# Two cross attentions without their hardware loop, with products in parts and a centring matrix in the norms

### What does this kernel compute?

```python
# four layers, each: x = norm(x + self_attention(x)); x = norm(x + cross(x)); x = norm(x + ffn(x))
def _layernorm(x, axis=-1, eps=1e-05):
    m = jnp.mean(x, axis=axis, keepdims=True)
    v = jnp.var(x, axis=axis, keepdims=True)
    return (x - m) / jnp.sqrt(v + eps)

# x (8, 100, 128), ctx_1024 (8, 1444, 128), 16 heads of 8; layer 0 with mask and biases,
# layer 3 without, its scores times 8 ** -0.5
Q = _split_heads(srcQ @ Wq + bq)
K = _split_heads(srcK @ Wk + bk)
V = _split_heads(srcV @ Wv + bv)
scores = jnp.einsum('bhqd,bhkd->bhqk', Q, K)
...   # keys that the mask excludes take no part; softmax over 1444 keys; times V; output projection
```

### What does the change do?

In `x0` and `x3` the eight batches are written out, with no hardware loop. A batch's operand halves for two batches on are fetched once the transposed scores of its heads 0 to 7 (0 to 15) are done, where before it was the products; the transfers' order changes, also ahead of the first batch. Each product of four heads with the values is done in four parts, one behind each of the next four heads' scores. ScalarE reads keys, values and maxima out of PSUM (the masked values stay on VectorE), GpSimd splits the maxima, multiplies the masked keys by their mask and prepares the mask of a later batch. In all 14 norms a matrix (identity minus 1/128) gives the centred rows in one matrix product, and ScalarE's table for the logarithm is loaded at the norm's start. Some further table loads of ScalarE are moved forward in other stages.

```diff
@@ -174,6 +174,8 @@
...
+        centring = w("sel64")[:, 0:128]
         def half(a, h):
...
@@ -195,21 +197,22 @@
...
                 if c == 0 and h == 0:
-                    pe.wait_ge(sem("consts"), 2)
-                pe.matmul(PS[:, 6 + h, 0:HALF], mean_w[:, :], half(R, h), start=True, stop=True) \
-                    .then_inc(sem("ln_mean"), 1)
+                    pe.wait_ge(sem("consts"), 3)
+                pe.matmul(PS[:, 6 + h, 0:HALF], centring, half(R, h), start=True, stop=True) \
+                    .then_inc(sem("ln_centred"), 1)
             for h in range(2):
                 pe.wait_ge(sem("ln_square"), 2 * c + h + 1)
-                pe.matmul(PS[:, 6 + h, 0:HALF], mean_w[:, :], half(SQ, h), start=True, stop=True) \
+                pe.matmul(PS[:, 4 + h, 0:HALF], mean_w[:, :], half(SQ, h), start=True, stop=True) \
                     .then_inc(sem("ln_var"), 1)
...
         def norm_act(act, c):
+            act.preload_act_table(ACT.Ln)
             for h in range(2):
                 act.wait_ge(sem("ln_centred"), 2 * c + h + 1)
-                act.activation(half(SQ, h), half(R, h), ACT.Square).then_inc(sem("ln_square"), 1)
+                act.activation(half(SQ, h), PS[:, 6 + h, 0:HALF], ACT.Square).then_inc(sem("ln_square"), 1)
             for h in range(2):
                 act.wait_ge(sem("ln_var"), 2 * c + h + 1)
-                act.activation(half(SQ, h), PS[:, 6 + h, 0:HALF], ACT.Ln, bias=epsc[:, :]).then_inc(sem("ln_log"), 1)
+                act.activation(half(SQ, h), PS[:, 4 + h, 0:HALF], ACT.Ln, bias=epsc[:, :]).then_inc(sem("ln_log"), 1)
             for h in range(2):
...
@@ -221,16 +224,12 @@
...
             for h in range(2):
-                dve.wait_ge(sem("ln_mean"), 2 * c + h + 1)
-                dve.tensor_tensor(half(R, h), half(R, h), PS[:, 6 + h, 0:HALF], ALU.subtract) \
-                    .then_inc(sem("ln_centred"), 1)
-            for h in range(2):
                 dve.wait_ge(sem("ln_rstd"), 2 * c + h + 1)
                 if affine is None:
-                    dve.tensor_tensor(half(dst, h), half(R, h), half(SQ, h), ALU.mult).then_inc(sem("ln_out"), 1)
+                    dve.tensor_tensor(half(dst, h), half(SQ, h), PS[:, 6 + h, 0:HALF], ALU.mult).then_inc(sem("ln_out"), 1)
                 else:
                     gain, shift = affine
-                    dve.scalar_tensor_tensor(half(dst, h), half(R, h), gain, half(SQ, h), ALU.mult, ALU.mult) \
+                    dve.scalar_tensor_tensor(half(dst, h), half(SQ, h), gain, PS[:, 6 + h, 0:HALF], ALU.mult, ALU.mult) \
                         .then_inc(sem("ln_scaled"), 1)
...
@@ -282,6 +281,11 @@
...
+        def written_out(body):
+            for k in range(NB):
+                body(Step(k), k + 1 < NB, k + 2 < NB)
...
@@ -579,11 +583,15 @@
...
         q_parts = nc.dram_tensor("q_parts", (3, 128, NB * 2 * S), BF16, kind="Internal").ap()
+        def splits(batch, masked):
+            return 3 * batch + (max(0, batch - 2) if masked else 0)
         def cross_sync(sp, L, c, masked):
...
                 k = b.buf(ahead)
-                sync_wait(sp, *at(L, "split", b.n(3, 3 * ahead + 3)))
+                sync_wait(sp, *at(L, "split", splits(b.k + ahead + 1, masked)))
                 sp.dma_start(k_parts[k].rearrange("c p n -> p c n"), CB["kp"]).then_inc(of(L, "kw"), 16)
...
@@ -619,7 +627,7 @@
...
                     if ahead == 3:
-                        sync_wait(sp, *at(L, "kf", b.n(PIECES_OF_STEP, BEFORE + PIECES_OF_STEP)))
+                        sync_wait(sp, *at(L, "split", splits(b.k + 2, masked) + 1))
                     elif ahead:
...
@@ -639,39 +647,37 @@
...
             mask(zero, 1)
-            for ahead in range(2):
-                keys_in(zero, ahead)
-                for half_ in range(2):
-                    if ahead:
-                        sp.wait_ge(*at(L, "scores", 24 * half_ + 1))
-                    operand(zero, ahead, half_)
+            keys_in(zero, 0)
+            for half_ in range(2):
+                operand(zero, 0, half_)
+            keys_in(zero, 1)
+            sp.wait_ge(*at(L, "scores", 1))
+            operand(zero, 1, 0)
             sp.wait_ge(*at(L, "k", 9))
...
             maxima(zero, 0, 0)
+            sp.wait_ge(*at(L, "scores", 25))
+            operand(zero, 1, 1)
             def body(b):
-                n = 0 if b.i is not None else b.k
+                if b.k and b.k + 1 < NB:
+                    sync_wait(sp, *at(L, "t", b.n(3 * H)))
+                    operand(Step(b.k - 1), 2, 1)
                 maxima(b, 0, 1)
-                if n + 2 < NB:
+                if b.k + 2 < NB:
                     keys_in(b, 2)
-                if n + 1 < NB:
+                    sync_wait(sp, *at(L, "t", b.n(3 * H, 3 * (H // 2))))
+                    operand(b, 2, 0)
+                if b.k + 1 < NB:
                     maxima(b, 1, 0)
-                if n + 2 < NB:
-                    sync_wait(sp, *at(L, "pv", b.n(4, 2 + 2)))
-                    operand(b, 2, 0)
-                if n + 3 < NB:
+                if b.k + 3 < NB:
                     sync_wait(sp, *at(L, "k", b.n(PIECES_OF_STEP, BEFORE + PIECES_OF_STEP)))
...
                     mask(b, 3)
-                if n + 2 < NB:
-                    sync_wait(sp, *at(L, "pv", b.n(4, 2 + 4)))
-                    operand(b, 2, 1)
-            with sp.Fori(0, 2) as i:
-                for k in range(2):
-                    body(Step(k, i))
-            for k in range(4, NB):
+            for k in range(NB):
                 body(Step(k))
...
@@ -729,18 +735,20 @@
...
-            def product(b, g):
-                pe.wait_ge(*at(L, "exp", b.n(4 * H, 4 * (4 * g + 4))))
-                if g == 0:
+            def product(b, g, part):
+                if part == 0:
+                    pe.wait_ge(*at(L, "exp", b.n(4 * H, 4 * (4 * g + 4))))
+                if g == 0 and part == 0:
                     pe.wait_ge(*at(L, "o", b.n(1, 1)))
-                for t, (t0, m) in enumerate(KT_TILES):
+                for t, (t0, m) in list(enumerate(KT_TILES))[3 * part:3 * part + 3]:
                     for q in range(4):
...
                                        start=(t == 0), stop=(t == NT - 1))
-                mm.then_inc(of(L, "pv"), 1)
+                if part == 3:
+                    mm.then_inc(of(L, "pv"), 1)
...
@@ -779,10 +787,15 @@
...
                             values(b, 1, n(h - 5), h - 10)
-                    if h % 4 == 3:
-                        product(b, h // 4)
-            steps(pe, body)
+                    if h >= 3:
+                        product(b, (h - 3) // 4, (h - 3) % 4)
+                    elif b.k:
+                        product(Step(b.k - 1), 3, h + 1)
+                if not following:
+                    for part in range(1, 4):
+                        product(b, 3, part)
+            written_out(body)
             pe.wait_ge(*at(L, "o", 1 + NB))
...
@@ -797,28 +810,64 @@
...
             zero = Step(0)
+            chain, links = of(L, "mlink"), 4
+            def mask(b, ahead):
+                k = b.buf(ahead)
+                pool.wait_ge(*at(L, "mask", b.n(16, 16 * ahead + 16)))
+                pool.tensor_scalar(CB["m01"], CB["mask"].bitcast(I32), 0.0, 0.0, ALU.is_equal, ALU.is_equal).then_inc(of(L, "m01"), 1)
+                pool.wait_ge(*at(L, "op1", b.n(208, 208 * (ahead - 1))))
+                pool.wait_ge(*at(L, "m01", b.n(1, ahead + 1)))
+                pool.tensor_scalar(CB["mrow"][k][0:2], CB["m01"][0:2], 0.0, wcol("maskab", 0)[0:2], ALU.is_equal, ALU.mult) \
+                    .then_inc(of(L, "mrow"), 1)
...
-                n = lambda j: b.n(3, 3 * ahead + j)
+                n = splits(b.k + ahead, masked)
+                if masked and ahead == 2:
+                    pool.wait_ge(*at(L, "kf", b.piece(3) + 1))
+                    pool.tensor_tensor(CB["kf"], CB["kf"], CB["m01"], ALU.mult).then_inc(of(L, "split"), 1)
+                    n += 1
                 pool.wait_ge(*at(L, "split_act", b.n(3, 3 * ahead + 3)))
                 pool.tensor_tensor(CB["kf"], CB["kf"], CB["kp"][:, 0, :], ALU.subtract).then_inc(of(L, "split"), 1)
-                pool_wait(pool, *at(L, "split", n(1)))
+                pool_wait(pool, *at(L, "split", n + 1))
                 pool.tensor_copy(CB["kp"][:, 1, :], CB["kf"]).then_inc(of(L, "split"), 1)
-                pool.wait_ge(*at(L, "split", n(2)))
+                pool.wait_ge(*at(L, "split", n + 2))
                 pool.tensor_tensor(CB["kp"][:, 2, :], CB["kf"], CB["kp"][:, 1, :], ALU.subtract).then_inc(of(L, "split"), 1)
+            def split_maxima(b, ahead, n, j):
+                pool.wait_ge(*at(L, "kf", n + 1))
+                mc, neg = CB["mc"][j][0:8], CB["neg"][0:8]
+                base = 2 * ahead + j
+                done = lambda m: pool.wait_ge(*at(L, "mlink", b.n(2 * links, base * links + m)))
+                pool.tensor_copy(mc[:, 0, :], neg).then_inc(chain, 1)
```

(96 more changed lines are left out.)

### What does the profiler show before the change?

The page is one execution under the profiler, slowest core; times in us unless marked ns, Lnnn a source line. Parts: engine busy times, 40 slices in busy tenths (PEclk is TensorE's granted clock), DMA queues, the critical chain, the costliest instruction groups (busy, mean ns, idle before and its releaser), DMA issues. The chain is left out here.

```text
span 3188.6 us, 48725 instructions
## 1 busy us (share of the span) xinstructions
PE 2442.6 (77%) x18012; PEld 1565.8 (49%) x18012; DVE 1964.0 (62%) x3446; ACT 1193.6 (37%) x2004; POOL 841.2 (26%) x581
## 2 busy tenths in 40 slices
PE   6568878875669666798998999999853347898978
PEld 5326556632238454455554555556432224565743
DVE  6656667437842362576766766766448846666728
ACT  2214334633222233453445445533221112443555
POOL 2001001001410122175457435545511000010003
PEclk7658879975579877899999999998976656898979
DMA  1173545130001000000000000000000035545210
GB/s 69 47 121 81 103 83 97 18 124 0 0 19 60 9 0 26 17 16 23 7 17 7 16 23 7 7 14 7 1 37 0 0 68 85 99 81 89 48 69 37
DMA packets 53138, 130.06 MB, mean 41 GB/s; under 512 B 23684, under 2 KB 23684, under 8 KB 51644
## 3 DMA queue, kind: packets, MB, share of 16 engines
q1 hardware_dynamic: 52924, 127.16, 17.9%
HBM read 105.45 MB, written 20.69 MB: 40 GB/s over the span
## 5 line engine op out<-in xcount | busy, mean ns | idle before, releaser
L2462 POOL TENSOR_TENSOR arena<-arena,weights 120x800 f32<-120x800 f32 (+2 forms) x202 | 396.1, 2000 | 350.9 <-ACT weights L2090 350.9
L848 ACT ACTIVATE weights<-ps 120x400 f32<-120x400 f32 (+1 forms) x768 | 328.9, 509 | 390.5 <-PE ps L728 390.2
L1908 PE MATMUL ps<-arena 128*120 128x400 f32 (+2 forms) x832 | 322.6, 511 | 44.3 <-DVE arena L2276 34.5
L715 PE MATMUL ps<-arena 98*100 98x512 bf16 (+3 forms) x768 | 283.6, 438 | 68.9 <-issue 22.0
L1920 PE MATMUL ps<-arena 120*128 120x400 f32 (+2 forms) x832 | 315.9, 504 | 8.7 <-ACT arena L2100 8.7
L2276 DVE SCALAR_TENSOR_TENSOR arena<-ps,arena 120x800 f32<-120x800 f32 (+2 forms) x208 | 217.2, 1046 | 139.6 <-issue 113.8
L925 DVE TENSOR_REDUCE squares<-ps 100x1 f32<-100x512 f32 (+1 forms) x384 | 225.1, 650 | 121.5 <-PE ps L715 112.6
L728 PE MATMUL ps<-arena 101*120 101x100 bf16 (+1 forms) x3072 | 246.7, 232 | 55.7 <-ACT weights L848 29.6
L728 PEld LDWEIGHTS ps<-arena 101*120 101x120 bf16 (+1 forms) x3072 | 233.1, 147 | 96.2 <-ACT weights L848 42.9
L925 DVE TENSOR_REDUCE residual<-ps 100x1 f32<-100x512 f32 (+1 forms) x384 | 223.7, 649 | 54.8 <-PE ps L715 52.5
L805 POOL TENSOR_TENSOR arena<-arena 128x1444 f32<-128x1444 f32 x14 | 40.9, 2925 | 814.8 <-ACT arena L830 814.8
(11 more groups left out here) (364 smaller groups left out, 3879.8 us busy)
## 6 DMA issues: line engine op xcount, KB each, us to landing
arena<-k_parts SPq DMA_DIRECT2D x192, 180.5 KB
arena<-ctx_in SPq DMA_DIRECT2D x24, 722.0 KB, 6.8
k_parts<-arena SPq DMA_DIRECT2D x16, 1083.0 KB, 4.3
arena<-stages_in SPq DMA_DIRECT2D x18, 512.0 KB, 4.0
arena<-mask_in SPq DMA_DIRECT2D x8, 722.0 KB, 10.2
weights<-ctx_in SPq DMA_DIRECT2D x8, 722.0 KB
weights<-packed_in SPq DMA_DIRECT2D x1, 4826.0 KB, 21.5
arena<-q_parts SPq DMA_DIRECT2D x192, 25.0 KB
```

Of the source, the lines that this page charges most:

```text
L715: pe.matmul(PSF[0:S, CHUNK * first + c0:CHUNK * first + c0 + m], CB["qq"][k][0:phase1, h // 2, (h % 2) * S:(h % 2 + 1) * S], CB["kk"][k][0 ...
L848: act.activation(pt[0:rows, 4 * g:4 * g + 4, :].rearrange("p t s -> p (t s)"), PS[0:rows, 3 + g, 0:4 * S], ACT.Exp).then_inc(of(L, "exp"), ...
L1908: mm = pe.matmul(PS[0:XROWS[t], k + a, c:c + UB2], yt[b % 2][:, XCOL[t]:XCOL[t] + XROWS[t]], B2["u"][:, int(t == LAT), a * UB2:(a + 1) * U ...
L2462: pool.tensor_tensor(a, a, B2["big"][0:XROWS[t]], ALU.subtract).then_inc(sem("x2_sub"), 1)
```

### What were the times without the change?

| | |
|---|---|
| median of 3 runs | 3185.04 us (3181.64 to 3185.57) |
| profiled execution: its own time, its span | 3190.35 us, 3188.6 us |
| TensorE (PE) busy | 2442.6 us, 77% |
| VectorE (DVE) busy | 1964.0 us, 62% |
| ScalarE (ACT) busy | 1193.6 us, 37% |
| GpSimd (POOL) busy | 841.2 us, 26% |
| mean granted TensorE clock | 0.834 |

### What was predicted before the run?

The prediction saw no single engine as the limit all the time, with every engine waiting for TensorE in the cross attentions. Gains of 48 + 45 + 16 + 26 + 5 = 140 us gave 3045 us, range 2995 to 3110.

### Did it help?

Run time went down by 3.7%.

| | before | after |
|---|---|---|
| median | 3185.14 us | 3066.57 us (3057.34 to 3077.21, 4 runs) |
| ratio, 95% interval | | 0.9631 (0.9595 to 0.9668) |
| profiled execution: own time, span | 3190.35, 3188.6 us | 3072.08, 3070.0 us |
| masked cross attention, from norm to norm | 515.8 us | 472.2 us |
| last cross attention, from norm to norm | 488.8 us | 434.5 us |

The kernel is 3.7% faster. The two stages give 43.6 and 54.3 us of the 118.6 us by which the span fell. Stages are measured from the start of the last multiplication of one norm to that of the next. The page of the kernel after, its first part: busy us, share of the span, instructions.

A forecast was written before the change was run, and what follows sets the result against it.

The forecast's parts named there:

- the loop: Both cross attentions: a hardware loop turn costs 12 us; two turns in each of two stages give 48 us.
- the first maxima: Start of both cross attentions: one operand half less ahead of the small transfer saves 8 us each, 16 in all.
- the batches: Cross attentions: a batch without a turn falls from 47 to 50 us to 42 to 46; 45 us over twelve.
- the norms: Fourteen norms: each loses a 0.57 us subtraction and hides a 1.28 us table load, 26 us in all.
- late transfers as a danger: Masked stage: operand transfers start later, ahead of the small transfer of maxima; may cost a few us a batch.
- the way to the other side: Late transfers stop TensorE 15 us in each of seven batches of both stages, clock drops: 210 us lost, 3255 us.
- The reason that the prediction gave: Masked stage: a 2.9 us GpSimd multiplication and a ScalarE copy in the key split make operand transfers start later.
- the small transfer of maxima: Masked stage: operand transfers, some 10 us long, stand ahead of it; may cost a few us a batch.
- other table loads: Table loads outside the norms' logarithm, moved forward, give 5 us.

### Why was the prediction right?

The main cause of the gain is the hardware loop that was written out: alone in the kernel before it gave a ratio of 0.9845, 49 us of the 118.6 (49 is by the timed ratio; by the stages of the traces 50.8). What was left untaken is nearly as large as the whole gain. Late operand halves still hold TensorE at each batch's end, and without their fetches the kernel took 91 us less than after.

The prediction was 140 us, in four terms, and 3045 us; 118.6 us and 3066.57 us were measured. The terms for the loop and for the first maxima held, those for the batches and for the norms came out at about half.

1. *The loop: 12 us a turn, two turns in each of two stages, 48 us.* Held: 49 us timed. Measured from one small instruction of TensorE that stands at the same point of every batch, the batch's mark, the four turns cost 13.1, 12.0, 12.4 and 11.8 us. At a turn TensorE stood 3.02 and 7.48 us with nothing shown to wait for, and ran at a clock of 0.50 to 0.67 behind it. The Trainium skill, "Advanced Engine Details and Errata", section "Control Flow Timing", gives an unconditional branch about 51 ns; by that rule four turns would cost nothing, and the measurement decides against such a use of it. Why a turn costs microseconds was not isolated.

2. *A batch falls from 47 to 50 us to 42 to 46, 45 us in all.* This step missed. With the loop alone written out the six batches of a stage took 51.2 us each in the masked stage and 46.0 us in the other; in the kernel after they take 50.5 and 45.1 us, 9.7 us less in all twelve. The last two batches, which the sum had left out, got shorter by 7.3 and 8.0 us a stage: 25 us together.

   The work would fit in 39.1 and 39.8 us a batch, as the kernel without fetches of operands shows. But the first operand half of the batch after next can land only once its keys are projected, split, written to DRAM and read back. In the last stage this chain sets the batch: with the write left out the batches fell to 39.8 us although every half was fetched, and with the context's and the mask's transfers left out, which only share the queue, they took 46.9 us. In the masked stage they fell to 43.8 us without the write and stayed at 50.2 us without context and mask. What then still held them was another wait: GpSimd's two mask instructions of 5.1 us each stood ahead of its multiplication of the keys, ScalarE waited for that up to 4.3 us a batch, and TensorE 13.5 us in all for ScalarE.

   The prediction named late transfers as a danger, priced at a few us a batch, and as the way to the other side, priced at 15 us in each of seven batches and 210 us. They came, with a low clock behind each, and cost 11.4 us a batch in the masked stage and 5.3 us in the other, 100 us. They did not turn the result, and the traces show why they cost little against before: the batches with the loop alone written out were held too: in the masked stage's first six TensorE waited 28.7 us for ScalarE and VectorE, and its clock fell to 0.66 to 0.72 in a stretch of each batch looked at (240 to 450 us). With the change these waits are down to 0.7 us, and 37.9 us of waits for transfers stand in their place. The reason that the prediction gave is not borne out: the keys' write was issued on average 23.3 us behind a batch's mark in the masked stage and 19.3 us in the other, against 25.0 and 21.6 us with the loop alone written out, so the later split did not make it later. What changed is the work, which now ends before the chain does. The prediction also blamed the small transfer of maxima for standing behind the half. Issued ahead of it, the wait of 37.9 us only moved to the half itself and was 43.1 us.

   Of the step's 25 us most came from the products in parts. With whole products the kernel took 26 us more than after, 20 us of it in the two stages, and its first six batches were as long as with the loop alone written out (307.4 and 275.3 us against 307.5 and 275.8 us for six). What the moved evictions and the transfers' order gave in these batches is thus under 1 us a stage; the two were not separated.

3. *Less ahead of the first maxima: 16 us.* Held: the masked stage's wait of 14.16 us became 5.65 us, and the first batch's mark came 9.6 and 9.1 us earlier in the two stages than with the loop alone written out, 18.7 us. The transfers' order was not put back by itself.

4. *Norms 26 us, other table loads 5 us.* Over-sized by half. All stages but the two cross attentions and the one of the third layer gave 11.7 us, and the ends of the two 3.2 us: 15 us. From the second half of the residual's sum to the first of the norm's last two multiplications, the first norm fell from 7.08 to 5.67 us (131.82 to 138.90 us before, 132.31 to 137.98 us after), the last from 7.02 to 6.07 us. The sum took 0.57 and 1.28 us as if each stood alone on the path. Up to the second square the first norm gained 0.61 us and the last only 0.14 us; from there on they gained 0.80 and 0.81 us. For with the table loaded early, the logarithm of the last norm waits 0.30 us for the variance's product, which had run beside the load, and its two halves take 1.33 us instead of 1.08. The Trainium skill, "ScalarE: Activation LUTs", section "What ACT_TABLE_LOAD costs", gives such a load about 1283 ns; this trace agrees with 1.28 us each time.

The terms measured are 50.8 + 25 + 18.7 + 15 = 109.5 us by the traces. The other 9.0 us lie in the cross attention of the third layer, between norms 1102.8 us before and 1093.8 us after, of which the change touches only the norm at its end and a table load behind it. That stage took from 1085.9 to 1115.7 us in the profiled executions of the eight kernels, so 9.0 us there can't be put down to the change. The runs of after spread over 20 us too; whether that comes from the same stage is not shown, as one of them was profiled. That the total came within 22 us of the forecast is in part luck: 15.3 us came from the last two batches, which no term of the sum had counted, and 9.0 us from this stage.

### What carries over to other kernels?

A hardware loop is priced by the same mark in each batch: those with a turn stood out by 12 us here, with nothing shown to wait for.

Before counting what shorter engine work brings to a pipelined stage, add up the chain that feeds it, from the producer over DRAM to the landing, with the step at which its first link can start: here 39 us of work stood in batches of 50 and 45 us. If the chain is the longer one, lighter engines show only in the last steps, where nothing is fetched. A small transfer that stands last in a queue may be only the messenger: move it ahead, and see whether the wait goes or changes its reader. And the longest wait hides the next: once the keys' write was gone, GpSimd's mask instructions held the batch. Where two links of a short chain run side by side, as a norm's table load and its variance's product did, removing one gives the difference, not its length.

### What was not expected of the hardware?

GpSimd's two mask instructions take five times as long as the same ones on VectorE, and on either engine one over 2 partitions takes as long as one over 128. VectorE in the kernel before, then GpSimd after:

```profile
352.14 0.91 DVE L870 TENSOR_SCALAR arena<-arena 128x1444 f32<-128x1444 int32 x1 [0.24 <-DVE arena L917]
353.09 0.96 DVE L876 TENSOR_SCALAR residual<-arena,weights 2x1444 bf16<-2x1444 f32 x1
```

```profile
270.60 5.09 POOL L819 TENSOR_SCALAR arena<-arena 128x1444 f32<-128x1444 int32 x1 [22.10 <-DMA arena<-mask_in]
275.87 5.14 POOL L822 TENSOR_SCALAR squares<-arena,weights 2x1444 bf16<-2x1444 f32 x1 [0.18 <-DMA arena<-residual]
```

In the kernel after TensorE waits for neither, as they stand a batch ahead and GpSimd had waited 22.10 us for the mask; with the keys' write left out they held the key split, and TensorE waited 13.5 us behind them. And a wait of some 6 us costs TensorE more than itself: behind the one that ended at 265.85 us the clock was 0.53 from 270 to 280 us, and the same twelve transposed scores took 1.40 us instead of 0.82.
